# Eight-layer gated stack on one core: order of instructions in the quantised layer's first pass (the map) and in the start of the third attention layer (the fill)

**Profile.** One profiled execution on the slowest core, in us unless ns is written; L12 is line 12 of the kernel. 1 busy time (PEld: TensorE's weight loads), 2 busy tenths in 40 slices (PEclk: granted clock), 3 DMA queues, 4 the chain that ended last, 5 costly groups with the idle time before them and its releaser, 6 DMA issues.

```text
span 798.0 us, 20910 instructions
## 1 busy us (share of the span) xinstructions
PE 699.6 (88%) x7947; PEld 487.2 (61%) x7952; DVE 570.3 (71%) x1437; ACT 407.7 (51%) x754; POOL 420.0 (53%) x936
## 2 busy tenths in 40 slices
PE   5689999998999999999889776768999999598884
PEld 2356766765666666666578643435676766477663
DVE  4788877866677856665358878776898885557663
ACT  4266777764222222222166457754777767355551
POOL 6778666763102201010357457474777756678863
PEclk9699999999999999999899989787999999889997
DMA  5945443104442244424012024342332310001101
GB/s 146 221 148 172 123 111 91 49 3 107 108 104 64 57 100 107 102 53 88 8 46 67 1 81 158 93 104 83 98 106 82 106 46 3 14 14 54 51 19 38
DMA packets 64450, 64.32 MB, mean 81 GB/s; under 512 B 4688, under 2 KB 54560, under 8 KB 64032
## 3 DMA queue, kind: packets, MB, share of 16 engines
q1 hardware_dynamic: 63632, 59.04, 28.8%
q10 hardware_dynamic: 720, 3.95, 1.5%
HBM read 37.55 MB, written 5.51 MB: 54 GB/s over the span
## 4 chain that ended last, share of the span: by engine, by line
PE 24%; DVE 11%; POOL 8%; ACT 4%; issue 3%; DVEq 0%; POOLq 0%; ACTq 0%
PE later_ps L579 3%; PE later_ps L374 2%; DVE n_stats L72 2%; PE later_ps L360 2%; POOL n_rough L90 2%; DVE a_rowmax L392 1%; PE later_ps L378 1%; DVE m_seen_h L1276 1%; ACT a_probs L520 1%; POOL x L1922 1%; PE later_ps L599 1%; PE later_ps L334 1%; PE later_ps L2148 1%; PE later_ps L2076 1%; ACT a_parts_t L1379 1%
## 5 line engine op out<-in xcount | busy, mean ns | idle before, releaser
L88 POOL TENSOR_SCALAR n_eps_var<-n_mv 128x4 f32<-128x4 f32 (+1 forms) x34 | 10.7, 315 | 201.3 <-DVE n_mv L79 186.9
L802 ACT ACTIVATE m_silu<-ps_s 128x512 f32<-128x512 f32 x64 | 38.2, 597 | 116.8 <-PE ps_e L840 115.4
L392 DVE TENSOR_REDUCE a_rowmax<-ps_s 128x8 f32<-128x1024 f32 x64 | 78.0, 1219 | 17.1 <-PE ps_s L360 16.2
L392 DVE TENSOR_REDUCE a_rowmax<-later_ps 128x8 f32<-128x1024 f32 x64 | 78.0, 1219 | 16.4 <-PE later_ps L360 15.4
L520 ACT ACTIVATE a_probs<-later_ps 128x1024 f32<-128x1024 f32 x64 | 65.6, 1026 | 29.9 <-PE later_ps L378 28.0
L763 DVE TENSOR_TENSOR m_prod<-m_silu,ps_e 128x512 f32<-128x512 f32 x64 | 43.8, 684 | 51.0 <-ACT m_silu L802 51.0
L520 ACT ACTIVATE a_probs<-ps_e 128x1024 f32<-128x1024 f32 x64 | 65.6, 1025 | 26.8 <-PE ps_e L378 23.7
L839 PE MATMUL ps_s<-m_xs,wp 128*128 128x512 f32 x128 | 67.0, 605 | 0.0
L840 PE MATMUL ps_e<-m_xs,wp 128*128 128x512 f32 x128 | 65.4, 592 | 0.0
L768 DVE TENSOR_TENSOR m_hid<-m_prod,a_parts_t 128x512 f32<-128x512 f32 x64 | 44.5, 696 | 7.4 <-DVE m_prod L763 0.5
L840 PEld LDWEIGHTS ps_e<-m_xs,wp 128*128 128x128 f32 x128 | 24.5, 191 | 31.0 <-issue 31.0
(11 more groups left out here) (413 smaller groups left out, 1932.5 us busy)
## 6 DMA issues: line engine op xcount, KB each, us to landing
a_parts_t<-a_q_parts SPq DMA_DIRECT2D x96, 128.0 KB, 2.5
a_parts_t<-combine SPq DMA_DIRECT2D x16, 768.0 KB, 10.7
a_parts_t<-a_k_parts SPq DMA_DIRECT2D x48, 128.0 KB, 2.4
a_parts_t<-key_parts SPq DMA_DIRECT2D x48, 128.0 KB, 3.0
a_ctx_b<-ctx_t SPq DMA_DIRECT2D x16, 256.0 KB, 3.8
a_parts_t<-combine SPq DMA_DIRECT2D x16, 256.0 KB, 3.9
a_cs<-ctx_t SPq DMA_DIRECT2D x16, 256.0 KB, 3.0
key_parts<-a_k_parts SPq DMA_DIRECT2D x6, 384.0 KB, 2.6
```

The lines of the kernel that those rows point to most:

```text
L392: dve.tensor_reduce(self.rowmax[n % self.BUFS][:, :, 4 * half:4 * half + 4], self.ps_s, AX.X, ALU.max).then_inc(self.max_ready, 1)
```

**Old kernel.**

| | before |
|---|---|
| median of 3 runs | 797.79 us (795.14 to 798.13) |
| the profiled execution's own time | 800.0 us |
| its span | 798.0 us |
| granted TensorE clock, mean | 0.951 |
| busy: PE / DVE / ACT / POOL | 88% / 71% / 51% / 53% |
| rows of the map | about 463 to 492 us of the span |
| rows of the fill | about 496 to 542 us of the span |

**Reference program.**

```python
def quant_linear(x, w, b):
    s_in = max(x) / 255                      # one scale over the whole tensor
    xq = clip(round(x / s_in), 0, 255) * s_in
    s_w = max(abs(w), axis=1) / 127
    wq = clip(round(w / s_w), -128, 127) * s_w
    bq = round(b / (s_in * s_w)) * (s_in * s_w)
    return xq @ wq.T + bq
def L1_ffn(x):  return quant_linear(relu(quant_linear(x, w1, b1)), w2, b2)     # 128 -> 512 -> 128
def L2_xattn(query, ctx):                    # 16 heads of 8 features
    q, k, v = heads(query @ Wq.T + bq), heads(ctx @ Wk.T + bk), heads(ctx @ Wv.T + bv)
    return merge(softmax(q @ k.T / sqrt(8)) @ v) @ Wo.T + bo
...
x = x + tanh(g_ffn[1]) * L1_ffn(layernorm(x))
x = x + tanh(g_xattn[2]) * L2_xattn(layernorm(x), ctx)
```

**Change tried.** Nothing is computed otherwise; instructions change places on their engines. In the map, ScalarE scales the rows of group n+2 ahead of the keys of group n from n = 1 on. In the fill, VectorE normalises the rows of group 1 ahead of the scaled rows of group 5, and takes the first four row maxima ahead of the last scaled rows. GpSimd waits for the first normalised rows before its second addition, makes the last parts of the first queries ahead of addition 3, and its last addition comes last. TensorE turns the first rows and makes the first queries two products later, behind the outputs there, and splits the last group's outputs in halves among the first scores. Score 1, half 1, comes ahead of `shifted(0, 0)`.

```diff
--- before.py
+++ after.py
@@ -1314,20 +1314,20 @@
                 self.stats(dve, 1)
             if n == 5:
                 heads.queries_rest(dve, 0)
+            if n == 6:
+                heads.normalise(dve, 1)
             if n > 0:
                 self.scaled_rows(dve, n - 1)
             if n == 3:
                 heads.normalise(dve, 0)
-            if n == 6:
-                heads.normalise(dve, 1)
             if n == 7:
                 self.stats(dve, 2)
         heads.row_maxima(dve, 0, 0)
+        heads.row_maxima(dve, 0, 1)
+        heads.row_maxima(dve, 1, 0)
+        heads.queries_rest(dve, 1)
+        heads.row_maxima(dve, 1, 1)
         self.scaled_rows(dve, GROUPS - 1)
-        heads.row_maxima(dve, 0, 1)
-        heads.queries_rest(dve, 1)
-        heads.row_maxima(dve, 1, 0)
-        heads.row_maxima(dve, 1, 1)
 
     def scaled_rows(self, dve, n):
         dve.wait_ge(self.y_ready, n + 1)
@@ -1361,11 +1361,12 @@
         raised(0)
         raised(1)
         for n in range(GROUPS):
+            if n > 0 and n + 2 < GROUPS:
+                raised(n + 2)
             heads.keys_scalar(act, n, self.bank(6))
             if n == 0:
                 self.front_scalar(act, self.LAST - 1)
-            if n + 2 < GROUPS:
-                raised(n + 2)
+                raised(2)
             heads.values_scalar(act, n, self.bank(7))
 
     def second_scalar(self, act):
@@ -1378,10 +1379,10 @@
                 act.wait_ge(self.again, i + 1)
                 act.activation(self.u[n % 2][:, f], self.bank(i % 4), ACT.Relu, bias=self.bias_h[:, f:f + 1],
                                scale=self.scale_h[:, f:f + 1]).then_inc(self.u_ready, 1)
-                if n == 5 and f == 1:
-                    heads.take_rows(act, 0)
-                if n == 6 and f == 0:
+                if n == 6 and f == 1:
                     heads.take_queries(act, 0)
+            if n == 5:
+                heads.take_rows(act, 0)
 
     def turn_peak(self, pe, col):
         pe.wait_ge(self.seen_ready, GROUPS + 3 + col)
@@ -1452,20 +1453,21 @@
                     pe.matmul(bank_rows(self.bank(7), 3), self.b2_cut[:], g["ident_bf"][:], start=True, stop=True)
                     pe.matmul(self.bank(7)[:, 128:256], self.steps[:, FT:5].to_broadcast([128, 128]), g["ident"], start=True, stop=True)\
                       .then_inc(self.out_turned, 1)
-                if n == 5 and f == 1:
-                    heads.turn_rows(pe, 0)
-                if n == 6 and f == 0:
-                    heads.queries(pe, 0)
                 if n > 1 and f % 2 == 1:
                     outputs(n - 2, slice(f - 1, f + 1))
+                if n == 5 and f == 3:
+                    heads.turn_rows(pe, 0)
+                if n == 6 and f == 1:
+                    heads.queries(pe, 0)
         outputs(6)
         heads.turn_rows(pe, 1)
-        outputs(7)
         pe.wait_ge(self.u_ready, self.UNITS - 2)
         heads.scores(pe, 0, 0)
+        outputs(7, slice(0, 2))
+        heads.scores(pe, 0, 1)
         heads.queries(pe, 1)
-        heads.scores(pe, 0, 1)
         heads.scores(pe, 1, 0)
+        outputs(7, slice(2, GB))
 
     def gpsimd(self, pool):
         heads = self.heads
@@ -1477,18 +1479,18 @@
 
         add_rows(0)
         self.after.invert(pool, 0, 1)
+        pool.wait_ge(heads.xn_ready, 1)
         add_rows(1)
         add_rows(2)
         self.after.invert(pool, 1, 2)
-        add_rows(3)
         heads.cut_q(pool, 0)
-        for n in range(4, GROUPS - 1):
+        for n in range(3, GROUPS - 1):
             add_rows(n)
-        self.after.invert(pool, 2, 3)
         heads.negate(pool, 0)
         heads.cut_q(pool, 1)
+        heads.negate(pool, 1)
+        self.after.invert(pool, 2, 3)
         add_rows(GROUPS - 1)
-        heads.negate(pool, 1)
 
 
 def bank_rows(bank, rows):
@@ -2320,9 +2322,9 @@
                 m1.second_tensor(pe)
                 pe.wait_ge(tail.kept, 4)
                 a.turn_negatives(pe, 0)
+                a.scores(pe, 1, 1)
                 pe.wait_ge(m1.u_ready, m1.UNITS)
                 a.shifted(pe, 0, 0)
-                a.scores(pe, 1, 1)
                 a.scores(pe, 2, 0)
                 a.scores(pe, 2, 1)
                 pe.wait_ge(m1.y_step, GROUPS)
```

**Effect.** The kernel now needs 0.68% less time.

| | before | changed |
|---|---|---|
| median of 7 runs each | 797.79 us | 792.06 us (790.93 to 793.44) |
| ratio, 95% interval | | 0.9932 (0.9918 to 0.9945) |
| the profiled execution's own time | 800.0 us | 792.06 us |
| its span | 798.0 us | 790.2 us |

The median is 5.7 us lower, 0.7%. Busy times of the kernel before, and then the first lines of the changed kernel's page: they have hardly moved, so the gain is mostly idle time.

A forecast was written before the change was run, and what follows sets the result against it. The order of the lists was taken to bound the time, with VectorE nearest to full. Map 2.5 plus fill 5 gave 7.5 us, shaded to 7: 797.8 - 7 = 790.8 us, range 786.5 to 795.0.

The forecast's parts named there:

- The map, counted at 2.5 us: Map: with scaling ahead of the keys, VectorE's idle 1.25 and 1.81 us nearly go, winning 2.5 us of time.
- The first normalised rows, counted at 2.0 us less: Fill: with GpSimd held back, the four normalising instructions take an estimated 1.0 us instead of 3.00, 2.0 less.
- The parts of the first queries some 4 us sooner: Fill: the parts of the queries, done at 522.4 us before, should be done some 4 us sooner.
- The first scores about 5 us sooner, needing only the parts: Fill: first scores, at 529.42 us behind the last group's outputs, now need only the parts and come about 5 us earlier.
- The wait of 2.17 us ahead of the fourth row maximum: Fill: the row maximum's 2.17 us idling behind shifted scores goes, while the late last scaled rows put 0.7 us back.
- The fill at 5 us, and the main loop earlier by as much: Fill: 5 us gained, not more, as halves of outputs wait for row maxima; the main loop starts earlier, keeping its pace.
- The forecast's strongest danger: Fill: waits for spread parts and for scaled rows cost 5 us each against 7 gained, giving 801 us; chance of slower 0.05.

**Why the prediction held, and which of its steps missed.**

**The outcome.** 790.8 us was forecast, with 786.5 to 795.0 as the range; 792.06 us was measured. The direction and the range held, and the gain was 5.7 us where 7 was forecast. That the total came so near is in part luck: the map gave 1.0 us more than its term and the fill 3.5 us less. The main cause of the measured gain is the map: from its first to its last maximum over all partitions (the two peaks) it went from 34.19 us to 30.71. With ScalarE's scaling ahead of the keys and nothing else changed, it took 30.29 us, and the kernel 793.61 us against 797.75, a ratio of 0.9945 (0.9930 to 0.9959). The fill's new order alone took 794.16 us, a ratio of 0.9952 (0.9935 to 0.9968), with 2.9 us less between the first normalised rows and the attention's first value products (the fill's last stretch); in the changed kernel 1.4 us of that were lost again between the second peak and the first normalised rows. The whole times don't tell the two parts apart; the lengths of the stretches do.

**The map, counted at 2.5 us.** Mechanism right, size too small. VectorE's two waits for scaled rows, 3.1 us, were to shrink by 2.5, as TensorE and ScalarE were close behind, and so they did, to nothing and 0.54 us. What the prediction left out is a further 1.0 us: VectorE's idle time in the map fell from 5.5 us (34.19 less 28.68 busy) to 2.5 (30.71 less 28.21), 0.5 more than by these two waits, and its busy time fell by another 0.5. TensorE hardly paced the map: in two profiles of the changed kernel its granted clock was 0.90 and 1.00, and the map 30.71 and 30.28 us.

**The first normalised rows, counted at 2.0 us less.** Right: 3.00 us became 1.12 with GpSimd held back until they are done, and without the hold they took 3.00 again. The stretch to the first value products was then 1.4 us longer. The whole kernel's time, 793.31 us without the hold against 792.06, doesn't prove that price by itself.

**The parts of the first queries some 4 us sooner.** Missed. With the fill's new order alone they were done 25.46 us after the second peak, before 27.47: 2.0 us sooner. VectorE's own step of the queries came 3.2 us sooner. GpSimd then lost 1.2: its inverse of group 1 still stood ahead of the parts, and their last subtraction took 2.02 us in place of 1.16, beside a rounding of VectorE.

**The first scores about 5 us sooner, needing only the parts.** The size was right: 5.14 us with the fill's new order alone, 3.85 in the changed kernel with its late start. What they waited for was not the parts: TensorE stood 2.41 us for the second transposes, which come before the scores in its list, until VectorE had the rows of group 1 ready. These took 3.9 us beside GpSimd's work, before 2.42. The wait of 2.17 us ahead of the fourth row maximum went, as forecast, but the third, which had waited for nothing, now waited 1.32 us.

**The fill at 5 us, and the main loop earlier by as much.** This is the step that failed. Of GpSimd's new order the prediction priced the held additions only, and put at nothing that the inverse deviation of group 2 now stands behind both negations of row maxima. The rows of group 2 need it; VectorE started them late and TensorE stood 2.41 us for them in place of 0.32. With only that inverse put back ahead of the negations, the kernel took 788.40 us against 797.75, a ratio of 0.9885, and the fill's last stretch was 29.76 us: 4.9 us less than before, which is the term of 5. With it late the stretch was 31.78 us. So the rest of the order was worth what was forecast, and 2 us were lost to one small step on an engine that stood idle 2.62 us shortly before.

**What no step foresaw.** At the start of the fill TensorE's granted clock fell to 1.2 GHz in every profile, but in both profiles of the changed kernel it came back some 3 us later than in the six of other kernels. So the first outputs of the fill ran at 1.2 GHz, eight products in 1.03 us and not 0.62, VectorE waited for them, and the stretch from the second peak to the first normalised rows grew from 15.25 to 16.64 us, 16.37 in the second profile. All six profiles of other kernels have a mean clock of 0.89 and 15.24 or 15.25 us there, even the one with the inverse early, whose instructions are the same up to there. What triggers it wasn't found; it stays open. With it the account closes: 3.5 us from the map, 2.9 from the fill's last stretch, 1.4 lost in between, 5.0 in sum, where the times give 4.6 and 5.4 us by two measured ratios. Behind the first value products the kernel kept its pace: 253.2 us to its end before, 251.7 and 253.6 in the two profiles of the changed kernel.

**The other side.** The forecast's strongest danger, that scores ahead of outputs leave TensorE waiting for the spread parts and that delayed additions hold VectorE's scaled rows, didn't come: no wait for the spread parts stands before the first scores. VectorE lost time elsewhere, in the rows of group 1, which ran beside a subtraction and two additions of GpSimd. With the inverse early and the scores put back behind the outputs, together with VectorE's last scaled rows, the last addition and one later score in their places of before, the last stretch was 3.1 us longer.

**What to carry to other kernels.**

When work moves ahead on two engines, follow every step of the third that was displaced to make room for it: here one small step, moved behind its consumer's turn, took back 2 of 5 us in its stretch. Cut the trace at events that all versions share (here two global maxima and the first value products) and compare the lengths between them; this told parts of 1 to 2 us that whole times of 800 us hardly can. A gap in an engine that gates a pass can be worth its whole length when the producer has the time to fill it (here 3.1 us of gaps, and a pass shorter by 3.5 to 3.9 us): look at the producer's order first.

**What the runs showed of the hardware.**

Element-wise work of VectorE and GpSimd hindered each other. Four normalising instructions of VectorE took 1.12 us with GpSimd waiting and 3.00 us beside two additions on GpSimd:

```profile
510.11 2.48 POOL L1476 TENSOR_TENSOR x<-t_rows,x 128x512 f32<-128x512 f32 x2
```

One rounding of 128x512 on VectorE took 0.42 us with GpSimd idle, and 1.32 us in the same map where it started 0.12 us behind a GpSimd subtraction of 1.16 us. Which of them is slowed depends on which comes first: a GpSimd subtraction took 1.16 us where it started ahead of a larger rounding of VectorE, which then took 1.69 us, and 2.01 us where it started behind such a rounding; most of these roundings took 1.22 us. The Trainium skill, page "SBUF — State Buffer", section "SBUF: two separate sides", says that the two engines share one pair of ports under a lock that is held for a whole instruction, where VectorE's instruction runs in a two-port mode or reads two inputs from SBUF. These numbers agree with that; in which mode VectorE ran isn't in the traces.

The granted clock of TensorE fell from 2.4 to 1.2 GHz in every profile 1.9 to 2.8 us after the second peak, behind waits of about 1.8 and 1.4 us between short products. In both profiles of the changed kernel it came back 9.4 and 8.7 us after the peak, in the six of other kernels after 5.6 to 6.2 us; eight products that it caught took 1.03 us, elsewhere 0.62. The Trainium skill, page "TensorE: Matmul & The Clock Gate", section "What's actually happening", says that the moment of the change varies from run to run of one kernel; six other profiles against these two leave open whether the later return was chance.
